# Six scheduling edits in one kernel: zero fills, query loads, rotation banks, weight splits, state waits, slot gathers

## The edit

- QS and KS are zeroed through views of 32-bit words, with half as many elements.
- TensorE no longer waits for all states before a linear pass; it waits in outputs 1 and 4 for the states they need.
- The linear stacks' first query load stands ahead of the stores of the keys' parts. In the softmax inputs the first query load is divided around the last stores, and the second stands behind the first key load.
- The rotation's eight products go through three PSUM banks in turn, each with a signal of its own, instead of two banks in pairs.
- The 16 weight splits stand in chunks 16 to 25 of two linear passes, eight in each, instead of chunks 0 to 21 of one.
- The statistics of X1 are taken half by half right behind its sums.
- The last batch's slot gathers go one in each tile instead of two.

```diff
-SPLIT_AT = [0, 1, 2, 4, 5, 6, 8, 9, 10, 12, 13, 14, 16, 17, 19, 21]
+SPLIT_AT = [(b, n) for b in (1, 2) for n in (16, 17, 18, 20, 21, 22, 24, 25)]
...
-            def load_linear_stacks(b):
-
-                for slot in range(2):
-                    wait_then(linear_stored[slot], PART_SUM * (2 * b + 2))
-                for g in range(G):
-                    if b:
-                        wait_then(pv_done, (b - 1) * ATT + (g + 1) * NS)
-                    load_q(g)
+            def linear_inputs(b):
+
+                def load_rest(g):
+
                     load_k(g)
                     for o in range(2):
                         r = 64 * o + ROWS
                         sp.dma_start(QS[r:r + 3, 2 * g:2 * g + 2, :], stack_rows[0, :, 0:2, :]).then_inc(stack_loaded[g], 16)
 
+                store_linear(b, 0)
+                store_linear(b, 1)
+                for slot in range(2):
+                    wait_then(linear_stored[slot], PART_SUM * (2 * b + 1))
+                if b:
+                    wait_then(pv_done, (b - 1) * ATT + NS)
+                load_q(0)
+                store_linear(b, 2)
+                store_linear(b, 3)
+                for slot in range(2):
+                    wait_then(linear_stored[slot], PART_SUM * (2 * b + 2))
+                load_rest(0)
+                for g in range(1, G):
+                    if b:
+                        wait_then(pv_done, (b - 1) * ATT + (g + 1) * NS)
+                    load_q(g)
+                    load_rest(g)
...
             def softmax_inputs(b):
 
-                store_soft_parts(b, 0)
-                store_soft_parts(b, 1)
-                store_soft_parts(b, 2)
+                for n in range(3):
+                    for i in range(3):
+                        store_soft(b, n, i)
+                store_soft(b, 3, 0)
                 wait_then(lpv_done, (b + 1) * CHUNKS)
                 for n in range(2):
                     wait_then(soft_stored[n], PART_SUM * (b + 1))
-                load_q(0)
-                store_soft_parts(b, 3)
-                load_q(1)
+                load_q(0, [0])
+                store_soft(b, 3, 1)
+                store_soft(b, 3, 2)
+                load_q(0, [1])
                 for n in range(2, 4):
                     wait_then(soft_stored[n], PART_SUM * (b + 1))
                 load_k(0)
+                load_q(1)
                 load_k(1)
...
-            store_linear_parts(0)
...
-            load_linear_stacks(0)
+            linear_inputs(0)
...
                 pe.wait_ge(ls_masked, b * CHUNKS + n + 1)
+                if n == 4:
+                    pe.wait_ge(kv_added, b * 3 + 3)
...
                 if c:
+                    if n == 1:
+                        pe.wait_ge(kv_added, b * 3 + 1)
...
                     if m == 0:
                         pe.wait_ge(lnt_copied, b * 2 + 2)
-                    else:
-                        pe.wait_ge(rope_read, b * 4 + m)
-                    w, wr = (W_Q, W_QR) if m < 2 else (W_K, W_KR)
-                    nc.tensor.matmul(PS[:, 5, :], W[:, w:w + D], XAT[:, half(m)], start=True, stop=True)
-                    nc.tensor.matmul(PS[:, 6, :], W[:, wr:wr + D], XAT[:, half(m)],
-                                     start=True, stop=True).then_inc(rope_full, 1)
+                        if b:
+                            pe.wait_ge(rank_read, b)
+                    for k, w in enumerate((W_Q, W_QR) if m < 2 else (W_K, W_KR)):
+                        i = 2 * m + k
+                        if i >= BANKS:
+                            pe.wait_ge(rope_read, b * 8 + i - BANKS + 1)
+                        nc.tensor.matmul(PS[:, 5 + i % BANKS, :], W[:, w:w + D], XAT[:, half(m)],
+                                         start=True, stop=True).then_inc(rope_full, 1)
...
             def linear(b, soft):
-                pe.wait_ge(state_done, b + 1)
...
                     if m >= LAST_GATHER and loaded < TILES:
-                        load_slots(B - 1, range(loaded, min(loaded + 2, TILES)))
-                        loaded += 2
+                        load_slots(B - 1, [loaded])
+                        loaded += 1
...
-            pool.memset(QS[:, :, :], 0.0)
-            pool.memset(KS[:, :, :], 0.0)
+            pool.memset(QS_ROWS, 0.0)
+            pool.memset(KS_ROWS, 0.0)
...
                         nc.vector.tensor_tensor(four(X1, m), rows_of(5 + m), four(X, m), ALU.add)
-                    dve.drain().then_inc(x_used, 1)
-                if n == E_STATS:
-                    layer_stats(X1, range(NT))
+                        dve.drain()
+                        layer_stats(X1, range(4 * m, 4 * m + 4))
+                    dve.sem_inc(x_used, 1)
...
-                    dve.wait_ge(rope_full, b * 4 + m + 1)
-                    nc.vector.tensor_tensor(TERMS[:, 0, :], PS[:, 5, :], ROPE[:, 0, half(m)], ALU.mult)
-                    nc.vector.tensor_tensor(TERMS[:, 1, :], PS[:, 6, :], ROPE[:, 1, half(m)],
-                                            ALU.mult).then_inc(rope_read, 1)
+                    for k in range(2):
+                        dve.wait_ge(rope_full, b * 8 + 2 * m + k + 1)
+                        nc.vector.tensor_tensor(TERMS[:, k, :], PS[:, 5 + (2 * m + k) % BANKS, :], ROPE[:, k, half(m)],
+                                                ALU.mult).then_inc(rope_read, 1)
...
-                    if b == 1 and n in SPLIT_AT:
-                        split_weights(SPLIT_AT.index(n))
+                    if (b, n) in SPLIT_AT:
+                        split_weights(SPLIT_AT.index((b, n)))
```

More of the change, by code:

```diff
@@ L106 @@
            L_GAP: 16, L_WEIGHTS: 17}
-E_TURN, E_OT, E_WO, E_STATS, E_AGG, E_RSA, E_RSB, E_NRM, E_NT, E_X1 = 0, 1, 2, 3, 4, 4, 5, 6, 7, 14
+E_TURN, E_OT, E_WO, E_AGG, E_RSA, E_RSB, E_NRM, E_NT, E_X1 = 0, 1, 2, 4, 4, 5, 6, 7, 14
 E_ROPE, E_V, E_TILE, E_MAX = 8, 12, 1, 18
@@ L263, in block_program @@
         nat_full, nat_added, nat_exp, kv_inputs = sem("nat_full"), sem("nat_added"), sem("nat_exp"), sem("kv_inputs")
-        kv_full, kv_added, state_done = sem("kv_full"), sem("kv_added"), sem("state_done")
+        kv_full, kv_added = sem("kv_full"), sem("kv_added")
         ls_full, ls_copied, ls_masked, lpv_done = sem("ls_full"), sem("ls_copied"), sem("ls_masked"), sem("lpv_done")
@@ L283, in block_program @@
                                                        sem("gap_exp"))
-        hots_ready, rank_full, map_ready = sem("hots_ready"), sem("rank_full"), sem("map_ready")
+        hots_ready, rank_full, rank_read, map_ready = (sem("hots_ready"), sem("rank_full"), sem("rank_read"),
+                                                        sem("map_ready"))
         hots_split, index_full, index_read, index_ready = (sem("hots_split"), sem("index_full"), sem("index_read"),
@@ L384, in store_part, with store_linear, store_soft, load_q @@
                 sp.dma_start(dst[:, row, :, half(n)], parts[:, i, :]).then_inc(stored, 16)
[L386 to L404, removed]
+            def store_linear(b, n):
+                wait_then(parts_ready, b * 8 + n + 1)
+                for i in range(3):
+                    store_part(n, i, SOFT_PARTS[n % 2], linear_stored[n % 2])
+            def store_soft(b, n, i):
+                signal, done = ((part1_done, b * 4 + n + 1), (part2_done, b * 4 + n + 1), (parts_ready, b * 8 + 4 + n + 1))[i]
+                wait_then(signal, done)
+                store_part(n, i, SOFT_PARTS[n], soft_stored[n])
+            def load_q(g, rows=range(2)):
+                for o in rows:
                     for r0, i0, n in Q_RUNS:
@@ L510, in batch @@
                 attend(b)
-                store_linear_parts(b + 1)
-                load_linear_stacks(b + 1)
+                linear_inputs(b + 1)
                 load_x(b + 1)
@@ L756, in prepare @@
                         pe.wait_ge(lnt_copied, b * 2 + 2)
-                    else:
-                        pe.wait_ge(rope_read, b * 4 + m)
-                    w, wr = (W_Q, W_QR) if m < 2 else (W_K, W_KR)
-                    nc.tensor.matmul(PS[:, 5, :], W[:, w:w + D], XAT[:, half(m)], start=True, stop=True)
-                    nc.tensor.matmul(PS[:, 6, :], W[:, wr:wr + D], XAT[:, half(m)],
-                                     start=True, stop=True).then_inc(rope_full, 1)
+                        if b:
[6 more added lines that the diff above has]
+                                         start=True, stop=True).then_inc(rope_full, 1)
                 if n == E_V:
-                    pe.wait_ge(rope_read, b * 4 + 4)
+                    pe.wait_ge(rope_read, b * 8 + 8)
                     rows_times(XAT, W[:, W_V:W_V + D], (5, 6), v_full)
@@ L1298, in project @@
                     dve.drain().then_inc(kv_added, 1)
-                    if r == 10:
-                        dve.sem_inc(state_done, 1)
                 if 1 <= r < 5:
@@ L1546, in soft_output @@
```

(2 more changed lines are left out.)

## What the kernel has to compute

```
# linear attention, causal, phi(x) = elu(x) + 1
kv = kv + k_t v_t^T ; ksum = ksum + k_t ; out_t = q_t kv / (q_t . ksum + 1e-6)
x = layernorm(x + out @ Wo.T + bo)
# second block
h = x + softmax_attention(rope(rmsnorm(x, g1) @ wq), rope(... @ wk), ... @ wv) @ wo     # causal
# 8 experts of hidden size 384, the best 2 of each token, weights renormalised
y = h + sum_e combine_e * (silu(n @ wg_e) * (n @ wu_e)) @ wd_e,   n = rmsnorm(h, g2)
x = layernorm(x + y)
```

## Where the time went without the edit

| | before |
|---|---|
| median of 3 runs | 1240.02 us (1237.41 to 1242.72) |
| profiled execution | 1243.48 us, span 1241.7 us |
| PE busy | 1006.9 us (81%) |
| PEld busy | 584.7 us (47%) |
| DVE busy | 826.7 us (67%) |
| ACT busy | 588.0 us (47%) |
| POOL busy | 416.2 us (34%) |
| chain that ended last | PE 49%, DVE 28%, ACT 6%, issue 6%, DVEq 5%, DMA 3%, SPq 2% |

### Profiler output for the unedited kernel

How to read it: one execution, slowest core, us unless ns; L and a number is a source line. 1 busy time by engine, 2 the same in 40 slices (tenths; PEclk the granted TensorE clock), 3 DMA queues, 4 the chain that set the end, 5 groups by cost and what they waited for, 6 DMA issues and landing times.

```text
span 1241.7 us, 24521 instructions
## 1 busy us (share of the span) xinstructions
PE 1006.9 (81%) x8420; PEld 584.7 (47%) x8488; DVE 826.7 (67%) x1933; ACT 588.0 (47%) x984; POOL 416.2 (34%) x594
## 2 busy tenths in 40 slices
PE   3685589988755799988888899888988899797982
PEld 1462233335532233346776333356774333297882
DVE  6426778867567887754768788653778786057764
ACT  1252046566411255765453465765442556754541
POOL 6250012224300121525642123345641354224751
PEclk8696789999877899999999899999999999999987
DMA  2511431144005000151242000241250010121332
GB/s 78 135 54 39 114 121 53 53 112 132 19 17 136 19 3 3 45 138 47 46 129 62 20 3 15 64 135 30 60 149 17 15 27 15 51 86 31 95 79 81
DMA packets 66142, 78.50 MB, mean 63 GB/s; under 512 B 12694, under 2 KB 47766, under 8 KB 65766
## 3 DMA queue, kind: packets, MB, share of 16 engines
q1 hardware_dynamic: 60134, 64.86, 18.3%
q0 software_dynamic: 5888, 12.07, 4.1%
HBM read 52.12 MB, written 27.92 MB: 64 GB/s over the span
## 4 chain that ended last, share of the span: by engine, by line
PE 49%; DVE 28%; ACT 6%; issue 6%; DVEq 5%; DMA 3%; SPq 2%; POOL 1%; POOLq 0%; ACTq 0%
DVE MXP L1433 9%; PE PS L798 8%; PE PS L781 7%; PE PS L725 6%; PE PS L843 6%; ACT WORK L1036 4%; PE PS L852 3%; PE PS L626 3%; PE PS L611 2%; PE PS L644 2%; PE PS L631 2%; PE PS L652 1%; DVE WORK L1694 1%; PE PS L860 1%; PE PS L728 1%
## 5 line engine op out<-in xcount | busy, mean ns | idle before, releaser
L1036 ACT ACTIVATE WORK<-PS 128x1024 f32<-128x1024 f32 (+3 forms) x384 | 292.0, 813 | 284.0 <-PE PS L781 283.2
L1433 DVE TENSOR_REDUCE MXP<-PS 128x1 f32<-128x512 f32 (+3 forms) x608 | 360.8, 654 | 63.0 <-PE PS L728 25.8
L1128 POOL TENSOR_SCALAR_AFFINE_SELECT WORK<-WORK 128x256 f32<-128x256 f32 (+1 forms) x384 | 189.2, 501 | 589.0 <-ACT WORK L1036 485.3
L725 PE MATMUL PS<-KS,QS 128*128 128x512 bf16 (+3 forms) x726 | 219.8, 342 | 48.6 <-DVE MXP L1433 29.9
L781 PE MATMUL PS<-QS,KS 128*128 128x512 bf16 (+3 forms) x742 | 175.2, 330 | 14.1 <-ACT WORK L1036 9.9
L798 PE MATMUL PS<-WORK,VS 128*9 128x512 f32 (+3 forms) x1536 | 161.6, 493 | 7.9 <-POOL WORK L1128 6.8
L725 PEld LDWEIGHTS PS<-KS,QS 128*128 128x128 bf16 x768 | 75.5, 99 | 192.7 <-DVE MXP L1433 141.7
L1168 POOL DMA_INDIRECT out_rows<-WORK,SCATTER x92 | 94.7, 1030 | 124.1 <-ACT WORK L1066 114.0
L781 PEld LDWEIGHTS PS<-QS,KS 128*128 128x128 bf16 x768 | 65.1, 99 | 90.8 <-ACT WORK L1036 45.3
L728 PE MATMUL PS<-CSTB 128*128 128x128 bf16 x512 | 103.1, 229 | 3.0 <-DVE MXP L1433 1.5
L1001 ACT COPY WORK<-PS 128x512 f32<-128x512 f32 x128 | 74.3, 589 | 56.5 <-PE PS L611 56.5
(11 more groups left out here) (221 smaller groups left out, 1421.9 us busy)
## 6 DMA issues: line engine op xcount, KB each, us to landing
q_parts<-PARTS SPq DMA_DIRECT2D x48, 128.0 KB, 2.3
QS<-q_parts SPq DMA_DIRECT2D x64, 96.0 KB
KS<-k_parts SPq DMA_DIRECT2D x64, 96.0 KB
QS<-q_parts SPq DMA_DIRECT2D x64, 64.0 KB
KS<-k_parts SPq DMA_DIRECT2D x64, 64.0 KB
k_parts<-PARTS SPq DMA_DIRECT2D x24, 128.0 KB, 2.3
KS<-out_rows SPq DMA_DIRECT2D x6, 512.0 KB, 6.5
XT<-in_x_cols SPq DMA_DIRECT2D x4, 512.0 KB, 3.6
```

Of the source, the lines that this page charges most:

```text
L725: last = nc.tensor.matmul(PS[:, bank, m * n:(m + 1) * n], QS[:, 2 * g + j // 2, tile(qt)], KS[:, 4 * g + j, k0:k0 + n], start=True, stop=n ...
L1036: nc.scalar.activation(probs[:, at % 2, 2 * pair:2 * pair + 2, 0:n], PS[:, 2 * pair:2 * pair + 2, 0:n], ACT.Exp, scale=SCALE).then_inc(exp ...
L1128: pool.affine_select(out=v, in_=v, compare_op=ALU.is_ge, fill=0.0, base=0, pattern=[[0, heads], [1, P]], channel_multiplier=-1).then_inc(d ...
L1433: nc.vector.tensor_reduce(MXP[:, slot, heads[0]:heads[0] + len(heads), qt], src, AX.X, ALU.max).then_inc(ring_read, 1)
```

## Expected

The prediction took a chain passing between TensorE and VectorE as the bound. Start 9, splits 6, rotation and loads 6 and last experts 3 sum to 24 us, less 1 us for collisions: 1217 us, range 1208 to 1228.

## Timing with the edit

Run time went down by 2.6%.

| | before | after |
|---|---|---|
| median | 1238.83 us (4 runs, 1237.41 to 1242.72) | 1207.12 us (4 runs, 1205.72 to 1210.21) |
| ratio | | 0.9743, 95% interval 0.9712 to 0.9773 |
| span of the profiled execution | 1241.7 us | 1208.5 us |
| PE, DVE, POOL busy | 1006.9, 826.7, 416.2 us | 999.8, 822.0, 408.9 us |

The kernel is 31.7 us faster; 1217 us with a range from 1208 to 1228 was forecast. Of the 33.2 us between the two profiled spans, 26.1 us are idle time of TensorE (span less PE busy: 234.8 us before, 208.7 us after). The other 7.1 us are its busy time: as many matmuls (8420 in both profiles) at a mean granted clock of 0.917 before and 0.928 after.

What follows compares the result with a forecast made beforehand.

Steps and rivals of the forecast that it cites:

- Start: Up to the first linear scores: halved fill elements take 6.9 us off the chain, no wait for last state sum about 2; 9 us.
- Splits: Second linear pass: eight splits in idle time behind the soft rows of each pass remove 6.9 us, of which 6 counted.
- Rotation and key loads: Ahead of first two batches' attention: reordered query loads and three banks, letting TensorE work while VectorE multiplies, give 3 us each.
- Later batches: Rotation and loads after the first two batches: expert tiles stand there, so the change gives nothing.
- Last experts: Last batch's expert tiles: GpSimd's 3.8 us exceeds TensorE's 2.06 and one tile stalls; one gather per tile gives perhaps 3 us.
- The allowance of 1 us for new collisions: Whole kernel: 1 us taken off the summed gain of 24 us for new collisions.
- The way to a slower kernel: 32-bit fill twice as long per element, splits only moving their delay, later gathers stalling TensorE: about 1250 us, chance slower 0.02.

## Afterwards

### Why the prediction was wrong: each gain was there, most were larger, and one loss was not seen

The outcome is 31.7 us faster (1238.83 to 1207.12 us, ratio 0.9743, interval 0.9712 to 0.9773), where 23 us were forecast, from 1240.02 to 1217 us with 1208 us as the lower end. The main cause is that six waits on the chain that ends last went away, each in its own stage: TensorE's idle time fell by 26.1 us (234.8 to 208.7 us). By the start times of the two profiled executions the leads are 9.7 us at the start, 10.3 us from the second linear pass to its rotation, 8.7 us in the two first rotations and their key loads, 6.0 us in the last batch's experts, less 5.5 us ahead of the last two rotations. Another 3.8 us lie in stretches that none of the steps names, 1.9 of them between the fourth rotation and the last batch's experts.

The steps that failed are these: one tile's stall in the last experts was priced at 3 us and was worth 6.0 us; rotation and key loads of the first two batches were priced at 6 us and gave 8.7 us; and the later batches were put at nothing, but gave back 5.5 us, as statistics moved ahead of an expert tile's product. In the weight splits the idle time was sized right, and what came on top was the clock.

**Start: 9 us forecast, 9.7 us measured. Right in size; the fill's part is shown, the other part fits.** GpSimd's bf16 fill of the keys' stack ran until 21.5 us, and VectorE's first cast to bf16, 0.43 us elsewhere, stood until then (7.32 us). In 32-bit words the fill takes 6.93 us instead of 13.75 us and is over before the cast begins. With the bf16 fills alone put back the cast took 7.55 us and the first scores started 6.7 us later; the kernel took 1213.57 us, 6.5 us more. The other 3.0 us, forecast at 2, fit the dropped wait for all states: the scores started behind the last state sum before and behind the last state product after, and the last load that they need was issued at 44.5 us before, 6.1 us ahead of them. No run undoes that wait alone, and the query load moved forward in the same place. The Trainium skill, SBUF — State Buffer, section "Who interferes with whom", says that a VectorE cast in a two-port mode and a GpSimd instruction exclude each other for the whole instruction. The trace agrees: a cast of 0.43 us took 7.32 us. It also says there that a VectorE operation with two SBUF inputs meets only GpSimd instructions that read SBUF; the two operations of that kind just ahead of the cast, under the same fill, took the usual 0.69 us. That a memset takes a cycle for each element whatever its type is stated for VectorE in the Trainium skill, VectorE: DVE Perf Modes, section "Zero memsets can be issued as uint32 (trn2)"; on GpSimd an element took the same time in both types here, 0.84 ns in bf16 and 0.85 ns in f32.

**Splits: 6 us forecast, 10.3 us between the two traces, 8.3 us with the early splits put back. The wait was sized right; the rest is the clock.** The term was the difference between the second pass (55.5 us, with splits) and the third (48.6 us, without). The passes in the profiled executions (start and end, us, busy us of TensorE, its weight loads, VectorE, ScalarE and GpSimd, then TensorE's granted clock, the DMA share and GB/s), in order: the kernel before; early splits put back; the changed kernel; two gathers put back; bf16 fills put back; and the third pass of the kernel before:

```profile
286.01:341.55 55.54, 43.28 (x732) 30.16 (x728) 36.00 (x82) 28.36 (x51) 26.17 (x40) 0.91 0.24 66
269.53:324.25 54.72, 43.63 (x732) 30.36 (x728) 37.13 (x82) 28.37 (x51) 27.80 (x40) 0.91 0.22 65
271.74:318.20 46.46, 40.66 (x732) 28.55 (x728) 28.27 (x66) 28.26 (x51) 26.47 (x40) 1.00 0.24 72
269.13:316.97 47.84, 42.05 (x733) 29.61 (x729) 28.73 (x66) 28.34 (x51) 25.79 (x40) 0.96 0.24 74
274.68:323.84 49.16, 43.36 (x733) 30.31 (x729) 28.52 (x66) 28.38 (x51) 25.25 (x40) 0.93 0.26 72
543.09:591.74 48.65, 42.29 (x732) 29.75 (x729) 19.30 (x49) 28.37 (x51) 25.14 (x41) 0.96 0.29 81
```

The length less TensorE's busy time is its idle time. It is 12.3 and 11.1 us with the splits between the soft rows, and 5.8 us in every one of the six kernels with the splits behind them (5.78 to 5.80 us). So the splits' place is worth 5.3 to 6.5 us of waiting, which is what was forecast. The third pass was a fair yardstick: the five kernels with late splits and another part put back took 47.8 to 49.2 us for the second pass. The changed kernel's 46.5 us is the exception, and what makes it so is the clock. While VectorE normalises the soft rows TensorE is idle for most of the time (busy for 1.42 us and 0.53 us of the 4 us ahead of the first and the third row below). Then it got a clock near its 1.2 GHz level in the third pass of the kernel before (first row) and in the second pass with bf16 fills (third row), as in the second pass of every other kernel here (0.50 to 0.62 in the 4 us from the transposes on), but 2.4 GHz in the changed kernel's second pass (second row), behind 0.63 us of work in 4 us:

```profile
572.00:576.00 4.00, 4.00 (x36) 3.15 (x40) 0.29 (x2) 1.92 (x4) 0.64 (x1) 0.57 0.46 135
300.00:304.00 4.00, 3.90 (x65) 2.92 (x66) 3.27 (x10) 2.85 (x5) 1.30 (x2) 1.00 0.45 135
303.04:307.04 4.00, 4.00 (x27) 3.26 (x28) 2.61 (x6) 1.85 (x3) 0.64 (x1) 0.50 0.45 135
```

Of the 9.1 us between the two kernels' passes, 6.5 us are waiting and 2.6 us are busy time at another clock (43.28 to 40.66 us); of the 10.3 us from the state products to the rotation, 6.7 us are waiting and 3.7 us busy time (52.47 to 48.82 us). Only one execution of each kernel was profiled, so these traces don't tell how often the changed kernel gets that clock. Over the longer stretch from the state products to the rotation, six kernels with late splits needed 63.05 to 66.08 us and two with early splits 71.31 and 73.37 us. With the early splits put back the kernel took 1217.08 us, 10.0 us more; that is above what the wait accounts for.

**Rotation and key loads: 6 us forecast for the first two batches, 8.7 us measured. Mis-sized.** Three banks shortened the two rotations by 2.0 and 2.2 us, the order of the loads shortened the way from the last key part to the first score product by 1.7 and 2.7 us (23.78 to 21.80, 21.51 to 19.31, 10.50 to 8.76 and 10.89 to 8.16 us). With two banks alone put back the rotations took 23.56 and 22.92 us, with the old load order alone that way took 10.80 and 10.28 us: both parts carry weight, while the forecast had one lump of 3 us for each batch. Of the 22.92 us, 1.4 are a lower clock in one pair of products; the kernel before needed 21.51 us with two banks.

**Later batches: forecast to give nothing; they gave back 3.5 and 2.0 us.** The forecast had only looked for gains there and didn't price the moved statistics, though the edit was in the diff. The statistics of the sums, half by half, moved ahead of the expert tile's product on VectorE. In the first two batches no expert tile runs there. In the last two TensorE and ScalarE wait for that product: from the first sum to it 2.1 us before and 4.2 us after. With the statistics one slot later the stretch from the sums to the normalised rows fell from 11.85 and 11.13 us to 9.78 and 9.74 us (before: 9.58 and 9.87 us), and the kernel took 1206.21 us. Over the longer way from the third pass's state products to the third rotation's transposes the kernels took 72.23 us before, 75.71 us changed and 72.35 us with the statistics later; for the fourth pass 72.12, 74.09 and 71.51 us, and 74.23 to 74.35 us in the five kernels with another part put back. Part of the loss is the clock that followed: with early statistics the stretch took 11.85 us at a granted clock of 0.86 and 11.13 us at 1.00, so the statistics alone cost about 1.4 us a batch. The early statistics bring the first two batches nothing (7.44 and 6.85 us without them, 7.55 and 7.20 us with them; 8.22 and 7.88 us before, which stays unexplained). In the timed runs the difference, 0.9 us, is smaller than its interval of some 4 us, so the loss is shown in the trace and not in the total.

**Last experts: 3 us forecast, 6.0 us measured. The term was mis-sized.** GpSimd scatters each tile's rows and gathers those of later tiles. It needs 1.28 us for each gather or scatter, and with two gathers and a scatter in each tile of 2.06 us its scatters fell so far behind that ScalarE waited 6.5 us for one to land. The forecast saw that one tile stalls and called it perhaps 3 us, when the wait itself, 6.5 us, stood in the list of ScalarE's waits. With two gathers put back the wait was there again (6.0 us) and the last batch's experts took 53.71 us instead of 47.92; the kernel took 1214.68 us, 7.6 us more. Of the 5.8 us between these two, 1.3 are TensorE's busy time (47.56 and 46.23 us): the granted clock of these experts was 0.94 in both kernels with the stall and 1.00 in all six without it. ScalarE's row copies, the kernel before, then the changed one (idle us, times):

```profile
  PE PS L852: 80.6, 79
  DMA out_rows<-WORK,SCATTER: 6.5, 1
```

```profile
  PE PS L870: 82.6, 79
  issue: 0.7, 1
```

**The allowance of 1 us for new collisions** became 5.5 us ahead of the last two rotations, and 0.8 us by one late gather in the profiled execution of the changed kernel (a step of 3.30 us between two tile results, usually 2.48 us; in five other kernels with one gather in each tile 2.48 to 2.73 us). The way to a slower kernel that was named (fills at twice the time per element, splits that only move, late gathers at 12 us) failed in all parts but the last, and that one was less than a tenth of its size.

**What stays open.** The five parts that raised the time when undone raised it by 7.6, 10.0, 6.5, 9.4 and 8.3 us, 41.8 us together, more than the 31.7 us that all parts bring, even before the early statistics are counted. In the traces the stretches that those parts act on changed by 5.8, 8.3, 6.7, 5.4 and 4.2 us, 30.4 us together. The rest lies in stretches that the edits leave alone, the linear passes above all: from the second pass's state products to the rotation 63.05 us at a granted clock of 0.95 in the changed kernel, 66.08 us at 0.88 with two banks or with the old load order; from the third pass's state products to the first expert tile's result 62.29 us at 0.95, and 65.15, 64.00 and 65.24 us at 0.90 to 0.92 with bf16 fills, two banks or the old load order. Whether a shift of the stages brings about that clock, or chance does, these runs don't tell. So a single rise in time can't be read as the price of its part. The dropped wait for all states and the earlier query load of the linear passes have no run of their own.

### What to carry to other kernels

Price each wait from the row that names it: the 6.5 us for a scatter stood there and was called 3. Before a change in a stage's length is given a cause, split it into TensorE's idle and busy time: here the idle time of a pass was the same in six kernels to 0.02 us, while its length differed by 2.7 us with the clock. In an engine's program order ask of every instruction that moves forward what it now stands ahead of; the same edit can be idle in the batches where nothing waits and cost 1.4 to 2 us where an expert tile does. Fill zeros through the widest type, and keep a GpSimd instruction of many microseconds away from VectorE's casts.

### What the runs showed of the hardware

A GpSimd memset costs 0.85 ns per element and partition in f32 (8192 elements, 6.93 us) and 0.84 ns in bf16 (16384 elements, 13.75 us). A gather or scatter of 128 rows costs GpSimd 0.97 us and 0.30 us of issue behind it. With two gathers and a scatter for each tile, the scatter that ScalarE waited for landed 6.6 us after its issue in the kernel before and 6.1 us with two gathers put back, where the last scatter of the kernel, with nothing behind it, landed after 2.3 us. The same 794 instructions of TensorE in the second linear pass were busy for 48.9 us at a granted clock of 0.93 and for 52.1 us at 0.86, in two kernels that do the same work there. At the same place of that pass, behind the soft rows' normalisation, the granted clock was 1.00 in one kernel and 0.50 to 0.62 in all others.
